# Interleaving the second normalisation of an audio-tower kernel, with a new order on GpSimd, TensorE and ScalarE

### What is the reference?

```python
h = tok(x)                                  # patches @ W.T + b
a = layernorm(h)
out = attention(a) @ Wo.T + bo + a          # 8 heads of 16
out = layernorm(out) * gamma + beta
h = h + out
x3 = layernorm(h)
rc = conv1d(gelu(conv1d(x3, rc_w1, 3 taps)), rc_w2, 3 taps)     # logits, 10 experts
gates = softmax of the top 2 logits, zero elsewhere
y = sum over experts of gates * (elu(x3 @ e_w1 + e_b1) @ e_w2 + e_b2)
sh = conv1d(silu(conv1d(x3, sh_w1, 9 taps)), sh_w2, 1 tap)
h = h + layernorm(x3 + y + sh) * ln_g + ln_b
```

### What was edited?

- The second normalisation goes group by group among the first: TensorE adds the first group's sums between two context products, and VectorE reads the group's statistics there.
- GpSimd's order of powers, weight subtractions and transfer issues is another; the subtraction of the router's weights goes from GpSimd to VectorE.
- The matmuls without use, 7, 1 and 4 in number, become 5, 1, 2, 2 and 4, at other places.
- A weight copy of ScalarE goes behind the first normalised rows.
- The products `with_high(0, 1)` go from between the logits to behind them.
- x3 is put into the PSUM banks of the output by ScalarE, after an opening bf16 matmul in each bank, instead of by an identity matmul for four tiles and a VectorE addition for three; the first shared product of these four tiles takes the place of the identity matmul, and the second takes the place of the first.

```diff
@@ -57,6 +57,7 @@
 C_BANKS = (6, 2, 3)
 O_BANKS = (0, 1, 2)
 H2_BANKS = (5, 4, 7)
+ORDER_12 = ((1, 0), (1, 1), (2, 0), (1, 2), (2, 1), (2, 2))
 ROW_ORDER = (("o", 1), ("o", 0), ("h", 0), ("h", 1), ("o", 2), ("h", 2))
 X3_BANKS = (2, 3, 1)
 R_PARTS = [[range(0, 2), range(2, 4)], [range(4, NT)]]
@@ -83,7 +84,7 @@
 K_PLACE = [(5, 0), (7, 0), (1, 0), (2, 256)]
 V_BANK = (5, 7)
 XT_BANK = (3, 0, 3)
-FILL = (11, 7, 1, 4)
+FILL = (11, 5, 1, 2, 2, 4)
 IDLE_BANK, EPS_BANK, EPS_COL = 0, 6, 400
 
 HW = N // 2
@@ -301,6 +302,8 @@
 
         def ln_count(n, k):
 
+            if n in (1, 2):
+                return len(GROUPS) + ORDER_12.index((n, k)) + 1
             return n * len(GROUPS) + k + 1
 
         def tile_range(n, k):
@@ -487,31 +490,29 @@
             product_pv(pool, 2, 1)
             pool.wait_ge(S("es_done"), 4)
             product_pv(pool, 3, 2)
-            pool.wait_ge(S("rch_done"), 1)
-            pool.tensor_tensor(wrc1_l[:], wrc1_s[:], wrc1_h[:], ALU.subtract).then_inc(S("rc_split"), 1)
-
             def outer_low(k, g):
 
                 part = slice(g * DHID, (g + 1) * DHID)
                 l_ap, r_ap, h_ap = (t.rearrange("p g n -> p (g n)")[:, part] for t in (wu03_l[:, k], raw02[:, k], wu_h[:, 3 * k]))
                 pool.tensor_tensor(l_ap, r_ap, h_ap, ALU.subtract).then_inc(S("wu_l_pool"), 1)
 
-            inv_std(1, 0)
+            def rest_of_middle(u):
+
+                pool.wait_ge(S("wu_h_done"), 3 + u)
+                pool.dma_start(wu12[:, u], wu_h[:, 1 + u].bitcast(F32), accum_op=ALU.add).then_inc(S(f"wu{1 + u}_rest"), 16)
+
+            pool.wait_ge(S("rc_split"), 1)
             pool.wait_ge(S("wu_h_done"), 2)
             outer_low(0, 0)
+            inv_std(1, 0)
             outer_low(0, 1)
+            outer_low(0, 2)
             inv_std(1, 1)
-            outer_low(0, 2)
+            inv_std(2, 0)
+            outer_low(1, 0)
             inv_std(1, 2)
-            outer_low(1, 0)
-
-            def rest_of_middle(u):
-
-                pool.wait_ge(S("wu_h_done"), 3 + u)
-                pool.dma_start(wu12[:, u], wu_h[:, 1 + u].bitcast(F32), accum_op=ALU.add).then_inc(S(f"wu{1 + u}_rest"), 16)
-
             rest_of_middle(0)
-            for k in range(len(GROUPS)):
+            for k in (1, 2):
                 inv_std(2, k)
             for g in (1, 2):
                 outer_low(1, g)
@@ -697,6 +698,13 @@
                 pe.wait_ge(S("rows_in"), ROW_ORDER.index((kind, k)) + 1)
                 bias_row({"o": 3, "h": 4}[kind], ps[bank][:, 0:n * D], LN_GROUPS[k], False)
 
+            def second_sums(k):
+
+                for i in LN_GROUPS[k]:
+                    pe.wait_ge(S("scaled_mean"), i + 1)
+                    pe.wait_ge(S("diag_done"), i + 1)
+                    mm(h2_ps[i], xnT[:, i * P:(i + 1) * P], on[:, i, :], start=False, stop=(i == LN_GROUPS[k][-1])).then_inc(S("h2_mm"), 1)
+
             pe.wait_ge(S("k_done"), 2)
             values(1)
             pe.wait_ge(S("v_done"), 2)
@@ -730,6 +738,7 @@
             pe.wait_ge(S("pv1_1"), 1)
             contexts((1, 2), PV_PARTS[1][1], True)
             bias_in("o", 0)
+            bias_in("h", 0)
             pe.wait_ge(S("pv2_0"), 1)
             contexts((3, 4), PV_PARTS[2][0], False)
             attention_out(0)
@@ -744,23 +753,19 @@
             pe.wait_ge(S("pv3_1"), 1)
             contexts((5, 6), PV_PARTS[3][1], False)
             open_sums("h", 2)
+            second_sums(0)
             pe.wait_ge(S("pv3_2"), 1)
             contexts((5, 6), PV_PARTS[3][2], True)
             bias_in("o", 2)
-            for k in range(len(LN_GROUPS)):
+            for k in (1, 2):
                 bias_in("h", k)
             attention_out(2)
-            for tiles in LN_GROUPS:
-                for i in tiles:
-                    pe.wait_ge(S("scaled_mean"), i + 1)
-                    pe.wait_ge(S("diag_done"), i + 1)
-                    mm(h2_ps[i], xnT[:, i * P:(i + 1) * P], on[:, i, :], start=False, stop=(i == tiles[-1])).then_inc(S("h2_mm"), 1)
-            keep_going(FILL[1], IDLE_BANK)
-            for k in range(2):
+            for k in (1, 2):
+                second_sums(k)
+                keep_going(FILL[k], IDLE_BANK)
+            for k in range(len(LN_GROUPS)):
                 x3_transposes(k)
-            keep_going(FILL[2], IDLE_BANK)
-            x3_transposes(2)
-            keep_going(FILL[3], IDLE_BANK)
+                keep_going(FILL[3 + k], IDLE_BANK)
 
             def three(o_ap, w_h, w_l, x_h, x_l, first, last):
 
@@ -873,12 +878,12 @@
             for i in range(NT + 1):
                 logits(0, i)
             logits(1, 0)
-            with_high(0, 1)
             pe.wait_ge(S("gelu_done"), 4)
             logits(0, NT + 1)
             for i in range(1, NT + 2):
                 ins = logits(1, i)
             ins.then_inc(S("L_mm"), 1)
+            with_high(0, 1)
             with_low(0, 1)
             with_high(0, 2)
             with_low(0, 2)
@@ -922,17 +927,23 @@
                         product(c, m, part, part == 2)
                     if c == 2 and m == 2:
                         gate_transpose()
+                    if c == 3 and m == 2:
+                        pe.wait_ge(S("y1_done"), HC - 1)
+                        for bank, tiles in zip(Z_BANKS, TILES):
+                            n = len(tiles)
+                            mm(ps[bank][:, 0:n * D], ones_b[:], ones_b[:].rearrange("p (o d) -> p o d", o=1).broadcast_to([P, n, P]),
+                               start=True, stop=False).then_inc(S("opened"), 1)
 
             def second_bias(hf):
 
                 lo, hi = HALVES[hf]
                 mm(ps[Z_BANKS[hf]][:, 0:hi - lo], gatesT, b2sh_s[:, lo:hi], start=False, stop=False)
 
-            def shared_down(hf, c, opens=False):
+            def shared_down(hf, c):
 
                 pe.wait_ge(S("tsh_done"), c + 1)
                 for i in TILES[hf]:
-                    mm(z_ps[i], tsh[:, c, i * P:(i + 1) * P], wsh2_s[:, c, :], start=(opens and i == TILES[hf][0]), stop=False)
+                    mm(z_ps[i], tsh[:, c, i * P:(i + 1) * P], wsh2_s[:, c, :], start=False, stop=False)
 
             def last_block(hf):
 
@@ -942,13 +953,13 @@
                 if hf == 1:
                     ins.then_inc(S("z_mm"), 1)
 
-            pe.wait_ge(S("y1_done"), HC - 1)
             pe.wait_ge(S("ld_sh2"), 16)
             pe.wait_ge(S("ld_b2"), 16)
-            residual(Z_BANKS[0], x3, TILES[0])
+            pe.wait_ge(S("rows_in"), len(ROW_ORDER) + 2)
+            shared_down(0, 0)
             block_x(0)
             block_x(1)
-            shared_down(1, 0, True)
+            shared_down(1, 0)
             block_up(0)
             for step in range(2, NB + 3):
                 if step < NB:
@@ -956,14 +967,14 @@
                 if step <= NB:
                     block_up(step - 1)
                 if step == 3:
-                    shared_down(0, 0)
+                    shared_down(0, 1)
                 if step == NB + 2:
                     second_bias(0)
                 if step >= 3:
                     block_down(step - 3)
             second_bias(1)
             for hf in (1, 0):
-                for c in range(1, HC):
+                for c in range((2, 1)[hf], HC):
                     shared_down(hf, c)
                 pe.wait_ge(S("hot_done"), 1)
                 pe.wait_ge(S("y_last"), 2)
@@ -1109,10 +1120,10 @@
             act.wait_ge(S("wu_sum"), 32)
             A(wu_h[:, 1], wu12[:, 0], ACT.Copy, scale=-1.0).then_inc(S("wu_h_done"), 1)
             diagonals(2)
-            A(wu_h[:, 2], wu12[:, 1], ACT.Copy, scale=-1.0).then_inc(S("wu_h_done"), 1)
             act.wait_ge(S("nmr_done"), 1)
             for i in LN_GROUPS[0]:
                 A(x3_t[i], h2_ps[i], ACT.Identity, bias=nmr[:, 2, i:i + 1], scale=rstd[:, 2, i:i + 1]).then_inc(S("x3_act"), 1)
+            A(wu_h[:, 2], wu12[:, 1], ACT.Copy, scale=-1.0).then_inc(S("wu_h_done"), 1)
             for k in range(len(LN_GROUPS)):
                 act.wait_ge(S("x3T_mm"), k + 1)
                 A(by_tile(xh[:])[:, tile_range(2, k)], tile_columns(k), ACT.Copy).then_inc(S("xh_done"), 1)
@@ -1218,6 +1229,9 @@
                     act.wait_ge(S(f"ys_out{j % NY}"), 16 * (j // NY))
                 A(yb[:, j % NY, :], y_ps(j), ACT.Copy, scale=xb[:, j, X_GATE:X_GATE + 1]).then_inc(S("yb_done"), 1)
 
+            for hf in range(2):
+                act.wait_ge(S("opened"), len(ROW_ORDER) + hf + 1)
+                A(tiles3(ps[Z_BANKS[hf]], len(TILES[hf])), x3[:, TILE_RANGE[hf], :], ACT.Copy).then_inc(S("rows_in"), 1)
             tanh(3)
             blocks_x()
             block_exp(0)
@@ -1358,6 +1372,8 @@
                 product_pv(V, 3, part, True)
             dve.wait_ge(S("cT_done"), 1)
             link(V.memset(ps[EPS_BANK][:, EPS_COL:EPS_COL + NT], EPS))
+            dve.wait_ge(S("rch_done"), 1)
```

(29 more changed lines are left out.)

### Where does the old version spend its time?

How to read it: one execution, slowest core, us unless ns; L and a number is a source line. 1 busy time by engine, 2 the same in 40 slices (tenths; PEclk the granted TensorE clock), 3 DMA queues, 4 the chain that set the end, 5 groups by cost and what they waited for, 6 DMA issues and landing times.

```text
span 155.0 us, 3243 instructions
## 1 busy us (share of the span) xinstructions
PE 144.1 (93%) x1085; PEld 131.4 (85%) x1085; DVE 119.2 (77%) x357; ACT 81.2 (52%) x213; POOL 83.2 (54%) x84
## 2 busy tenths in 40 slices
PE   7999899999996799989999999999999999999950
PEld 2799699999996268979999989999999999979830
DVE  0179988988857597897476567999999999895771
ACT  2325930348359587991312326677777777741030
POOL 3173999799898870007777500254545555560230
PEclk9999999999999959999999999999999999999998
DMA  5999109928949999703981169999899993104204
GB/s 146 321 410 408 38 0 178 198 34 152 178 85 250 213 283 148 143 4 64 372 318 56 54 154 327 411 350 331 272 337 292 322 330 153 38 34 156 97 0 118
DMA packets 19907, 30.14 MB, mean 194 GB/s; under 512 B 4870, under 2 KB 14214, under 8 KB 19892
## 3 DMA queue, kind: packets, MB, share of 16 engines
q1 hardware_dynamic: 16984, 21.69, 45.2%
q0 software_dynamic: 1984, 7.09, 20.5%
q10 hardware_dynamic: 924, 1.17, 2.5%
HBM read 19.94 MB, written 5.28 MB: 163 GB/s over the span
## 4 chain that ended last, share of the span: by engine, by line
PE 80%; DVE 7%; ACT 3%; POOL 3%; DMA 3%; issue 1%; DVEq 0%
PE psum L785 15%; PE psum L813 13%; PE psum L827 12%; PE psum L672 7%; PE psum L655 7%; PE psum L561 4%; PE psum L935 4%; PE psum L584 4%; DMA xT_s<-xT 3%; PE psum L800 2%; POOL rstd L446 1%; PE psum L578 1%; DVE stats L1263 1%; PE psum L685 1%; PE psum L973 1%
## 5 line engine op out<-in xcount | busy, mean ns | idle before, releaser
L535 POOL DMA_INDIRECT ys_rows<-yb,xid x22 | 21.2, 963 | 25.4 <-ACT yb L1219 25.4
L1209 ACT ACTIVATE wu<-psum,wring 128x128 f32<-128x128 f32 x92 | 26.1, 372 | 11.2 <-PE psum L813 11.2
L1507 DVE SCALAR_TENSOR_TENSOR tb<-psum,wring,wu 128x128 f32<-128x128 f32 x92 | 25.9, 344 | 0.8
L827 PE MATMUL psum<-wring,tb 128*128 128x128 f32 x184 | 24.6, 276 | 0.2 <-DVE tb L1507 0.2
L813 PE MATMUL psum<-xTb,wring 128*128 128x128 f32 x184 | 24.3, 275 | 0.3 <-issue 0.3
L827 PEld LDWEIGHTS psum<-wring,tb 128*128 128x128 f32 x184 | 22.4, 192 | 1.1 <-DVE tb L1507 1.0
L525 POOL DMA_INDIRECT xs_rows<-xT_s,slot x14 | 13.9, 993 | 16.6 <-DVE slot L1440 12.6
L813 PEld LDWEIGHTS psum<-xTb,wring 128*128 128x128 f32 x184 | 22.4, 192 | 0.4 <-issue 0.4
L365 POOL TENSOR_TENSOR pv<-es,vt 128x896 f32<-128x896 f32 (+3 forms) x5 | 16.5, 3498 | 0.9 <-DVE es L1320 0.9
L672 PE MATMUL psum<-ident_s,pv 128*128 128x128 f32 x98 | 12.0, 273 | 0.0
L785 PE MATMUL psum<-dsf_h,wu_h 128*128 128x384 f32 (+1 forms) x48 | 11.5, 352 | 0.0
(11 more groups left out here) (189 smaller groups left out, 283.9 us busy)
## 6 DMA issues: line engine op xcount, KB each, us to landing
wring<-wexp SPq DMA_DIRECT2D x23, 514.0 KB, 5.0
wu<-raw POOLq DMA_DIRECT2D x2, 1536.0 KB, 11.4
raw<-wsh SPq DMA_DIRECT2D x2, 768.0 KB, 8.6
wu<-wu_h POOLq DMA_DIRECT2D x2, 768.0 KB, 9.9
xs_rows<-zero_s SPq DMA_DIRECT2D x1, 1472.0 KB, 9.4
ys_rows<-zero_s SPq DMA_DIRECT2D x1, 896.0 KB, 14.5
xT_s<-xT SPq DMA_DIRECT2D x2, 384.0 KB, 5.1
wu<-wsh SPq DMA_DIRECT2D x1, 768.0 KB, 6.7
```

The costliest lines, as they stand in the source:

```text
L535: pool.indirect_dma_start(ys_dram, bass.IndirectOffsetOnAxis(ap=xid[:, j:j + 1], axis=0), yb[:, j % NY, :], None)\
L827: ins = mm(y_ps(j), tb[:, j % NTT, c, :], wring[:, j % NR, W2 + c * P:W2 + (c + 1) * P], start=(c == 0), stop=(c == HC - 1))
L1209: ins = A(eb[:, j % NEB, c, :], ps[U_BANKS[j % NU]][:, c * P:(c + 1) * P], ACT.Exp, bias=wring[:, j % NR, B1 + c:B1 + c + 1])
L1507: ins = V.scalar_tensor_tensor(tb[:, j % NTT, c, :], ps[U_BANKS[j % NU]][:, c * P:(c + 1) * P], wring[:, j % NR, B1 + c:B1 + c + 1], eb[:, ...
```

### What were the times without the change?

| | before |
|---|---|
| time, median of 3 runs (lowest to highest) | 156.43 us (156.43 to 156.61) |
| profiled execution, its own time | 156.97 us |
| span in the profile | 155.0 us |
| TensorE matmuls busy | 144.1 us (93%) |
| TensorE weight loads busy | 131.4 us (85%) |
| VectorE busy | 119.2 us (77%) |
| GpSimd busy | 83.2 us (54%) |
| ScalarE busy | 81.2 us (52%) |
| granted TensorE clock, mean of the run | 0.986 |

### Faster or slower?

Faster: a run takes 0.79% less time than it did.

The changed kernel took 155.75 us (median of 16 executions, 155.17 to 156.18) against 156.88 us (16 executions, 156.28 to 158.26) of the kernel before: ratio 0.9921, 95% interval 0.9897 to 0.9945. It is faster, by 1.13 us between the medians. Every ratio here leaves out executions more than 1.5% above the fastest of their kernel, while the medians hold all. The execution in the trace took 156.12 us; its span is 154.2 us (before: 155.0 us).

The account below looks back on a forecast made before the run. No throughput limit around the change, but a chain of small steps across four engines before the convolution; 0.85 + 0.5 = 1.35 us at the old clock, 2.1 us with the clock held; predicted 154.7 us, range 153.7 to 156.1.

Parts of the forecast that it names:

- The two moves: Convolution start about 0.85 us earlier, plus net 0.5 us at the kernel's end: 1.35 us at the old clock.
- The roots ahead: Before the convolution: second normalisation's roots first on GpSimd remove up to 2.10 us; convolution starts about 0.85 us earlier.
- the interleaving: Before the convolution: VectorE takes the statistics of tiles 0 to 2 while TensorE still works on the attention.
- What was to be given back: Before the convolution: three of five tile sums (0.77 us by 1.28 us for five) delay attention; 1.47 us copy delays high parts.
- The clock: In the convolution: spread fills keep the clock up, ending it about 1.2 us sooner, about 0.75 us let through; chance one in two.
- The logits in one piece: Behind the convolution: gains almost nothing, as VectorE's 1.11 us low part ends later and holds the top-2 selection.
- The end: Kernel's tail: 0.86 us residual leaves TensorE, 0.91 us of shared products takes its place; net 0.5 us gained.
- the two opening matmuls: Opening matmuls in the output banks: cost about 0.4 us, estimated from 0.11 us for a 256-column opening.

Follow-up runs that it names:

- the changed kernel's second trace: The changed kernel without any edit, timed again beside the kernel before on the third chip: 156.93 us against 157.21 us, ratio 0.9971.

### Why was the prediction right on the side and the range, and which steps failed?

The forecast was 154.7 us within 153.7 to 156.1, from 156.43 us; 155.75 us was measured, beside 156.88 us of the kernel before. The gain forecast was 1.7 us, the gain found 1.13 us. The two moves that the prediction summed to 1.35 us gave 1.14 us by the stages; the rest of the 1.7 us, half of a 0.75 us for the clock, came only in small part. That the time still lies inside owes something to the width of the range.

All stages below are counted from TensorE's first transposes, because the loads at the start of the kernel land at different times from one execution to the next.

**The main cause.** Two parts make the gain, each about as large as the other. GpSimd takes the roots (powers of -0.5) of the second normalisation ahead of a weight subtraction and a transfer issue, which starts the router's convolution 0.65 us earlier; moved alone in the kernel before, these roots started it as early and brought the time to a ratio of 0.9949 (0.9917 to 0.9980). And the end of the kernel loses 0.90 us of TensorE's work on its last path for 0.39 us more ahead of the expert blocks; alone it brought a ratio of 0.9943 (0.9909 to 0.9978), and 0.51 us by the stages of its trace. At the full clock in both, and with nothing else in the way, the stages give 1.14 us.

**The roots ahead.** The prediction put the convolution 0.85 us earlier; it came 0.64 us earlier in the traced pair. The mechanism is right: with GpSimd's old order and ScalarE's old place for its copy put back into the changed kernel, the convolution starts 2.97 us later and the kernel takes 159.01 us. But the interleaving that the prediction counted in did nothing for this start: the roots alone, with sums and statistics in the old order, start the convolution at 43.95 us, against 44.00 us in the changed kernel. Up to the first counting matmul, behind the top-2 selection, the roots alone keep 0.45 us (54.00 instead of 54.45 us at the full clock) and the whole change 0.64 us (53.81 us). There the trace with the roots alone shows VectorE's differences idle for 0.92 us, behind a weight subtraction that had moved back in GpSimd's queue.

**What was to be given back.** The prediction held that ScalarE's 1.47 us weight copy would delay the high parts that the convolution needs. It holds up the first, whose transposes ended at 53.85 us, until 54.74 us; the transposes of the second end only at 55.07 us, and the third waits for its own until 56.0 us, long after the copy's end at 54.84 us. So this delay did not reach the convolution. The delay of the last attention output by the sums that now stand before it is there: it starts 0.86 us later (35.97 instead of 35.11 us).

**The clock.** The prediction gave one chance in two to a further 0.75 us, because the convolution ran at half the full clock in the trace before. This step took one execution for all of them. In 29 executions of the kernel before on one chip, the mean granted clock was 0.985 to 0.986 in five, as in that trace (0.986), with spans of 155.7 to 156.6 us, and 0.990 to 0.999 in the other 24, with a median span of 155.15 us. Most executions had nothing to win: without the five, the median time of the 29 falls only from 157.21 to 157.08 us. The Trainium skill, page "TensorE: Matmul & The Clock Gate", section "What's actually happening", says that the clock gate's watch runs freely and doesn't restart with the kernel, so that the point of change differs from run to run. These clocks of one and the same kernel agree with that, without showing it to be the reason here. The size was off too: of the 1.75 us by which the two traced executions differ at the counting matmul, 1.11 us is the clock, not 0.75 us, for at the full clock the old order has it at 54.45 us instead of 55.56 us.

The fills (matmuls without use) are needed all the same. Without those ahead of the last transposes the changed kernel had a mean clock of 0.967 to 0.985 in all ten executions and a ratio of 1.0021 (0.9973 to 1.0068) to the kernel before; with them it never fell under 0.989 in 28 executions. Spread in the same way in the old order they did not hold the clock, which was 0.977 to 0.985 in five of ten executions. A trace of that run shows a hole of 2 us behind the spread fills; that the hole is the reason is not shown, as the clock held in that trace.

**The logits in one piece.** Forecast as almost nothing, and so it is: the logits end at 62.9 us, and VectorE's low part holds the selection until 63.8 us.

**The end.** Forecast net 0.5 us, measured 0.51 us; the two opening matmuls, put at 0.4 us, took 0.39 us.

**The step that was missing.** The sum took it that an earlier convolution makes the expert blocks earlier by as much. A second path leads there: before the rows are scattered by expert, 23 KB of spare row numbers must have landed in the target, and they are written on the same queue behind two large fills. Where that landing did not hold it, the first scatter started at 56.65 us in the changed kernel and at 57.29 us in the old order at the full clock. The landing came at 54.4 to 57.4 us in four traces with the old sums and statistics, and at 55.3 to 59.0 us in five with the new ones, where it held the scatter back in three. With the old end put back into the changed kernel, the first scatter waited until 3.1 us past its slots, and the first block started at 81.92 us, where the old order at the full clock has it at 80.83 us. The changed kernel by itself, timed again on another chip than that run, kept only a ratio of 0.9971 (0.9935 to 1.0006); with the row numbers written ahead of the second fill it came to 0.9923 (0.9893 to 0.9952) there. So how much of the middle's 0.65 us is seen depends on a transfer that no step of the prediction looked at. What makes that landing early in one execution and late in another is not settled.

### What carries over to other kernels?

Before a gain on one path is carried to the end, look for what else the next stage waits for, a transfer above all, and how much margin it has. Take the granted clock of a stretch from many executions and not from one trace, before pricing its recovery. And when several moves are made together, the order on the engine that the others wait for may hold most of the gain: try it alone.

### What was not expected of the hardware?

A write of 23 KB in pieces of 8 bytes landed 14.2 to 20.6 us after its issue, where the fill of 1472 KB issued ahead of it landed after 9.4 to 11.7 us. The two lines from the changed kernel's second trace (name, queue, KB, us to landing):

```profile
xs_rows<-zero_s SPq DMA_DIRECT2D x1, 1472.0 KB, 11.2
...
xs_rows<-spare_id SPq DMA_DIRECT2D x1, 23.0 KB, 18.7
```

Written ahead of the second fill in the changed kernel, it took 18.4 us from issue to landing, hardly less; it landed sooner because it was issued 3.9 us earlier. In the kernel before it took 14.2 us with that swap and 16.5 us without, so the two pairs do not agree on what the place in the queue is worth. And the start of the kernel, the same code in every run here, put the first transposes anywhere from 11.40 to 14.70 us, which is more than the whole effect of the change: stages have to be compared from a common point.
